# First attention of a two-layer block: one visit to the narrow tiling per row, two more key sums over pairs, the join of maxima one item later

### What does this kernel compute?

```python
# first attention: 32 heads of 32, 8 key heads (4 query heads share one); 512 queries, 1024 keys per batch entry
q = einsum(layernorm(x), wq); k = einsum(ctx, wk); v = einsum(ctx, wv)
scores = einsum('bhqd,bhkd->bhqk', q, k) / sqrt(32)
attn = softmax(scores)                       # float32
out = einsum('bhqk,bhkd->bhqd', attn, v)
x = x + out @ wo.T
# then a mixture-of-experts layer, a second attention (32 heads of 128) and a second mixture
```

### Which lines change?

Both key blocks of a row are multiplied with V in one call of `pv0`, after item 3 of the next row; `pair_sums` stay after items 5 and 13, where now no `pv0` stands. The key sums of rows 2 and 3 of group 6 and of rows 0 and 1 of group 7 go over pairs; the adding for group 6 is GpSimd's, that for group 7 VectorE's. The exp tiles have 12 rooms. `out0` comes one item later, and the maxima of a group are joined after the next group's second item of the stream (`JOIN0` 0 to 1).

```diff
-RX0, RE0 = 8, 11
+RX0, RM0, RE0 = 8, 11, 12
...
+                last0 = sb("last0", [P, 2 * T], F32, inner)
...
         def direct0(g, u):
-            return g == KV0 - 1 or (g == KV0 - 2 and u >= 2)
+            return g == KV0 - 1 and u >= 2
...
-            def pv0(g, u, i):
-                first, last = u == 0 and i == 0, u == UT - 1 and i == 1
+            def pv0(g, u):
+                first, last = u == 0, u == UT - 1
...
-                if first and direct0(g, u):
-                    pe.wait_ge(row0_out, g)
-                pe.wait_ge(exp0_done, chunk0(g, R0 - 1, u, i) + 4)
-                for j in range(R0):
-                    e = room0(g, j, u)[:, i * T:(i + 1) * T]
-                    mm = pe.matmul(ps[strip(j), OB0, :], v0[:, 2 * u + i, g * HD0:(g + 1) * HD0], e, start=first, stop=last, skip_group_check=True)
-                if direct0(g, u):
+                pe.wait_ge(exp0_done, chunk0(g, R0 - 1, u, 1) + 4)
+                for i in range(2):
                     for j in range(R0):
                         e = room0(g, j, u)[:, i * T:(i + 1) * T]
-                        mm = pe.matmul(ps[strip(j), RB0, :], ones0[:, :], e, start=first, stop=last, skip_group_check=True)
+                        mm = pe.matmul(ps[strip(j), OB0, :], v0[:, 2 * u + i, g * HD0:(g + 1) * HD0], e,
+                                       start=first and i == 0, stop=last and i == 1, skip_group_check=True)
+                if direct0(g, u):
+                    for i in range(2):
+                        for j in range(R0):
+                            e = room0(g, j, u)[:, i * T:(i + 1) * T]
+                            mm = pe.matmul(ps[strip(j), RB0, :], ones0[:, :], e, start=False, stop=last and i == 1, skip_group_check=True)
...
+            PAIR_AT, LATE_AT = 13, 5
...
-                    if g == KV0 - 2 and i == 13:
+                    if j == R0 - 1 and (g > 0 or u > 0):
+                        pv0(*((g, u - 1) if u > 0 else (g - 1, UT - 1)))
+                    if g < KV0 - 1 and i == PAIR_AT:
                         pair_sums(g, 0)
-                    if j % 2 == 1 and (g > 0 or u > 0):
-                        pv0(*((g, u - 1) if u > 0 else (g - 1, UT - 1)), j // 2)
-                    if g < KV0 - 2 and i == 13:
+                    if g > 0 and i == LATE_AT:
+                        pair_sums(g - 1, 1)
+                    if g == KV0 - 1 and i == PAIR_AT:
                         pair_sums(g, 0)
-                    if 0 < g < KV0 - 1 and i == 5:
-                        pair_sums(g - 1, 1)
-            for i in range(2):
-                pv0(KV0 - 1, UT - 1, i)
+            pv0(KV0 - 1, UT - 1)
...
-                    if g > 0 and i == 3:
+                    if g > 0 and i == 4:
                         out0(g - 1)
-                    if g > 0 and i == (3 if direct0(g - 1, UT - 1) else 6):
+                    if g > 0 and i == 6:
                         sums0(g - 1)
...
-                if g < KV0 - 2:
+                if g < KV0 - 1:
                     add_pair(g, 1)
...
-            JOIN0 = 0
+            JOIN0 = 1
...
-                    if g > 0 and i == GT - 1:
+                    if 0 < g < KV0 - 1 and i == GT - 1:
                         invert0(g - 1)
+            v.wait_ge(pair_used, pair0(KV0 - 1, 0))
+            v.sem_inc(dve_steps, 1)
+            for j in range(R0):
+                v.wait_ge(exp0_done, chunk0(KV0 - 1, j, 1, 1) + 4)
+                v.tensor_tensor(esum[:, j, :], room0(KV0 - 1, j, 0), room0(KV0 - 1, j, 1), ALU.add).then_inc(pair_added, 1)
+            invert0(KV0 - 2)
```

More of the change, by code:

```diff
@@ L181, in block_program @@
         with ExitStack() as part:
-            more0 = sb("more0", [P, RE0 - RX0, 2 * T], F32, part)
+            more0 = sb("more0", [P, RM0 - RX0, 2 * T], F32, part)
         k1h_odd = sb("k1h_odd", [P, S1], F32R)
@@ L431, in chunk0, with row_of @@
             return 2 * tile0(g, j, u) + i
-        def round0(g, u, i):
-            return g * C0 + 2 * u + i
+        def row_of(g, u):
+            return g * UT + u
         def room0(g, j, u):
@@ L440, in room0 @@
                 return ex[:, n, :]
-            return more0[:, n - RX0, :]
+            return more0[:, n - RX0, :] if n < RM0 else last0[:, :]
         def pair0(g, p):
@@ L689, in _ @@
                     load_g(G_WO0 + 3, rows(wo0, 3))
-            wait(pv0_done, round0(KV0 - 1, UT - 1, 1) + 1)
+            wait(pv0_done, row_of(KV0 - 1, UT - 1) + 1)
             load_ctx(1, 0)
@@ L1369, in exp0 @@
                     row, head = divmod(user, R0)
-                    sc.wait_ge(pv0_done, round0(*divmod(row, UT), 1) + 1)
+                    sc.wait_ge(pv0_done, row + 1)
                     if not direct0(*divmod(row, UT)):
@@ L1379, in out0 @@
             def out0(g):
-                sc.wait_ge(pv0_done, round0(g, UT - 1, 1) + 1)
+                sc.wait_ge(pv0_done, row_of(g, UT - 1) + 1)
                 sc.copy(act[:, g, :], ps[:, OB0, :]).then_inc(o0_free, 1)
```

### What did one profiled run look like?

One profiled execution on the slowest core, in us unless ns is written; L12 is line 12 of the kernel. 1 busy time (PEld: TensorE's weight loads), 2 busy tenths in 40 slices (PEclk: granted clock), 3 DMA queues, 4 the chain that ended last, 5 costly groups with the idle time before them and its releaser, 6 DMA issues.

```text
span 910.6 us, 11842 instructions; the slowest of 8 cores (902.8 to 910.6 us)
## 1 busy us (share of the span) xinstructions
PE 870.1 (96%) x4414; PEld 646.2 (71%) x4414; DVE 457.0 (50%) x690; ACT 434.4 (48%) x684; POOL 444.8 (49%) x211
## 2 busy tenths in 40 slices
PE   6999999999999999999999999987899999998987
PEld 6988865555555337888788888865688888887865
DVE  2447787777767403752404231164455555655653
ACT  3252166565656573413311142355475675665741
POOL 4734357675767413426343233536154664652645
PEclk9999999999999999999999999999899999999998
DMA  8675222211220025523622147698438648656352
GB/s 218 180 205 130 71 54 54 67 37 32 66 66 14 15 60 152 162 81 104 209 92 68 48 143 241 195 250 235 128 104 252 176 119 232 182 122 157 93 150 70
DMA packets 83353, 114.61 MB, mean 126 GB/s; under 512 B 20528, under 2 KB 42288, under 8 KB 83280
## 3 DMA queue, kind: packets, MB, share of 16 engines
q1 hardware_dynamic: 83296, 113.86, 44.9%
HBM read 92.58 MB, written 14.96 MB: 118 GB/s over the span
## 4 chain that ended last, share of the span: by engine, by line
PE 84%; DMA 3%; DVE 3%; SPq 3%; POOL 2%; issue 2%; ACT 2%; POOLq 0%; ACTq 0%; DVEq 0%
PE ps L817 18%; PE ps L819 18%; PE ps L818 18%; PE ps L957 7%; PE ps L978 7%; PE ps L922 6%; PE ps L946 4%; PE ps L994 3%; SPq L618 2%; DMA x<-in_wq_dram 1%; PE ps L982 1%; DMA graw_more<-in_wq_dram 1%; PE ps L880 1%; POOL xl L1548 1%; DVE nmp L1750 1%
## 5 line engine op out<-in xcount | busy, mean ns | idle before, releaser
L1548 POOL TENSOR_TENSOR gl<-graw,gh 128x1024 fp32r<-128x1024 f32 (+1 forms) x81 | 168.2, 2077 | 294.1 <-ACT gh L1303 294.1
L1736 DVE TENSOR_REDUCE half<-ps 128x1 f32<-128x512 f32 x256 | 161.8, 683 | 58.7 <-PE ps L922 58.5
L1303 ACT ACTIVATE gh<-graw 128x1024 fp32r<-128x1024 f32 (+1 forms) x82 | 76.6, 934 | 202.7 <-PE ps L819 181.9
L1376 ACT ACTIVATE ex<-ps 128x512 f32<-128x512 f32 x190 | 100.3, 605 | 61.2 <-PE ps L957 60.8
L922 PE MATMUL ps<-kp,qp 96*128 96x512 f32 x256 | 106.2, 415 | 3.4 <-DVE half L1736 3.3
L957 PE MATMUL ps<-qp,kp 98*128 98x512 f32 x256 | 103.9, 425 | 0.9 <-ACT ex L1376 0.6
L1666 DVE TENSOR_TENSOR pl<-ps,ph 128x512 fp32r<-128x512 f32 x96 | 65.5, 686 | 72.1 <-ACT ph L1303 72.1
L1303 ACT ACTIVATE ph<-ps 128x512 fp32r<-128x512 f32 x96 | 57.3, 598 | 88.7 <-PE ps L946 88.7
L922 PEld LDWEIGHTS ps<-kp,qp 96*128 96x128 f32 x256 | 79.3, 310 | 17.2 <-DVE half L1736 9.0
L957 PEld LDWEIGHTS ps<-qp,kp 98*128 98x128 f32 x256 | 48.0, 191 | 54.4 <-ACT ex L1376 26.8
L1863 DVE TENSOR_REDUCE nmax<-ps 128x1 f32<-128x1536 f32 x32 | 56.2, 1757 | 51.9 <-PE ps L819 51.8
(11 more groups left out here) (248 smaller groups left out, 1971.6 us busy)
## 6 DMA issues: line engine op xcount, KB each, us to landing
graw<-in_wq_dram SPq DMA_DIRECT2D x24, 512.0 KB, 5.0
graw<-in_wo_dram SPq DMA_DIRECT2D x24, 512.0 KB, 4.7
craw<-in_ctxT_dram SPq DMA_DIRECT2D x15, 512.0 KB, 4.7
graw<-in_w_kv_dram SPq DMA_DIRECT2D x24, 256.0 KB, 2.8
qp<-qh SPq DMA_DIRECT2D x64, 64.0 KB, 2.0
graw<-in_wbase_dram SPq DMA_DIRECT2D x8, 512.0 KB, 3.4
graw<-in_w_kv_dram SPq DMA_DIRECT2D x8, 512.0 KB, 4.1
x<-in_wq_dram SPq DMA_DIRECT2D x8, 512.0 KB, 4.4
```

Of the source, the lines that this page charges most:

```text
L1303: return sc.activation(o, i, ACT.Copy, scale=scale)
L1376: sc.activation(room0(g, j, u)[:, i * T:(i + 1) * T], ps[:, st_bank(c), :], ACT.Exp).then_inc(exp0_done, 1)
L1548: return po.tensor_tensor(o, i, h.bitcast(F32), ALU.subtract)
L1736: v.tensor_reduce(half0[:, g % 2, j, t, half:half + 1], ps[:, item_bank(g, k), :], X, ALU.max).then_inc(mx0_done, 1)
```

### How long did it take before?

| | |
|---|---|
| median of 3 runs | 912.72 us (912.45 to 1009.93) |
| the profiled execution | 912.38 us, its span 910.6 us (core 0, the slowest; the eight cores 902.8 to 910.6) |
| TensorE busy | 870.1 us (96%), mean granted clock 0.991 |
| VectorE, ScalarE, GpSimd busy | 457.0, 434.4, 444.8 us |
| first attention's score tiles (L957) | 256, started from 112.8 to 338.1 us |
| 202 to 230 us: busy of 28 us | TensorE 27.31, VectorE 21.00, ScalarE 16.76, GpSimd 18.61, clock 1.00 |
| the same, 230 to 258 us | 27.34, 19.20, 15.68, 16.98, clock 0.94 |
| waits, 118 to 344 us: VectorE's maxima for TensorE (L922) | 47.6 us |
| waits, the same: TensorE for VectorE's maxima | 8.0 us (weight loads) and 3.3 us (matmuls) |

### What happened to the run time?

The edit saved 1.1% of the run time.

The changed kernel takes 901.77 us (median of 6 runs, 901.1 to 902.89), beside 912.59 us for the kernel before: ratio 0.9889, 95% interval 0.9872 to 0.9906. The ratio is that of the fast runs alone: two of the six runs of the kernel before were slow ones of over 1000 us, and the other four have a median of 912.03 us. That is 10.1 us less (912.03 x 0.0111), between 8.6 and 11.7.

What follows compares the result with a forecast made beforehand. TensorE's own time per row was taken to bound the first attention. Switches 5.3 plus sums 3.5 less runs of maxima 5 plus join 3.5 gave about 7 us less: 905.5 us, range 900.5 to 911.5.

Steps and rivals of the forecast that it cites:

- TensorE sets the pace: First attention: TensorE, busy 27.3 of 28 us, sets the pace, so its own time per row is what counts.
- Switches, 16 times 0.33 us, 5.3 us: First attention's narrow matmul visits: 63 become 47, each saving 0.33 us for going narrow and back, 5.3 us saved.
- Runs of eight maxima, 17 rows at 0.3 us, 5 us given back: Rows without a sum in their middle: seventh and eighth maxima wait about 0.3 us for VectorE, 17 rows, 5 us lost.
- Two more sums over pairs, 3.5 us: Key sums: directly summed rows go from six to two, eight blocks fewer, four added for two pairs; 3.5 us saved.
- The join, 0.6 us in six groups, 3.5 us: Join of a group's maxima: falls just before a 2 us visit, better hidden, 0.6 us in six groups, 3.5 us saved.
- In the last group little changes: Last group of the first attention: ScalarE's exps bind as much as TensorE, so little changes.
- The strongest way to a slower kernel: Long visit starves VectorE: 0.8 us lost per row instead of 0.3, the join on top, kernel ends at 916 us.

### Why was the prediction right in its direction and range, and which terms were off?

The forecast was 905.5 us, 7 us less, within 900.5 to 911.5. The kernel took 901.8 us, and the ratio 0.9889 makes it 10.1 us less. The stage that changed, from the first score tile of the first attention to the first wide matmul behind its last narrow one, went from 229.3 to 220.8 us, 8.5 us less. A visit below is an unbroken run of narrow matmuls, a distance is that from the start of one visit to the start of the next, and a block is the four narrow matmuls of one key block.

**The main cause.** Most of the time came from VectorE's join of a group's maxima no longer stopping TensorE. Before, TensorE lost 1.43 us at that point in each of five groups (a distance of 4.5 us instead of 3.08), 7.2 us in all; in the changed kernel the distance there, 3.94 us, is that of any other row with a sum in its middle. Two parts of the change did this together. Moving the join one item later in the kernel before, and nothing else, took the loss from 1.43 to 0.82 us and the stage from 229.3 to 226.3 us. The rest went with the merged visit, 1.86 us long, under which VectorE is held without anybody waiting: with two visits per row, the copy of the products an item earlier and everything else as changed, the distance had its 0.83 us extra again, 4.1 us in five groups, of which the shorter runs of maxima, less their switches, gave 1.5 back, and the stage was 223.5 us instead of 220.8. With the merged visits kept and only the join put back by an item, 0.40 us in each of five groups returned.

**TensorE sets the pace: right, but for the long runs.** Where VectorE was not held, two items took before what their matmuls and one switch take, 3.08 us, and what the stage lost the kernel lost too: 8.5 us in the stage, 8.4 in the median core's span. In the changed kernel's runs of eight maxima VectorE sets the pace.

**Switches, 16 times 0.33 us, 5.3 us: right in price, but worth nothing net.** The traces have 62 visits before and 46 now (the prediction said 63 and 47, since the last two run together), and the difference is 16. In groups 1 to 5 six visits instead of eight save 0.66 us a group.

**Runs of eight maxima, 17 rows at 0.3 us, 5 us given back: mechanism right, size off per row.** It is 0.48 us a row (6.31 against 5.83 us), in 12 full rows, 5.8 us: a row late in group 6 or in group 7 has no such stream. Ahead of the first visit another 0.5 us goes: it comes 9.86 us after the first score tile, where the 7.47 of before and two more items (1.88) make 9.35. The wait also begins with the fifth maximum and not with the seventh, although VectorE's pace was read a little too slow: maxima in a run start 0.60 us apart, and 2.48 us for four, 0.62 each, counts the tail of the last. With maxima over 256 columns the rows fell to 5.81 us and the kernel to 0.9832 of before. So per group merging saves 0.66 us of switches and gives 0.96 us back; as a saving of switches alone it is a small loss.

**Two more sums over pairs, 3.5 us: right.** With those rows summed directly the stage was 2.7 us longer, where four blocks less two switches make 2.8.

**The join, 0.6 us in six groups, 3.5 us: this term was mis-sized, and it is the step that failed.** I took the length of one subtraction (2.81 us) and guessed its effect, instead of reading the distance between visits at each join. That reads 1.43 us in five groups, 7.2 us, twice the term. The join that I did read, the one of 2.81 us at the end of group 6, is the one that cost nothing: no maxima follow it, and the distances around it are 2.69 us on either side. Group by group the account closes: 29.50 (a group before) less 1.43 less 0.66 plus 0.96 is 28.37 us, the measured time of a group, so five groups give 5.7 us.

**In the last group little changes: nearly so, but it hid a loss.** From the start of the visit after item 5 of group 6 to the end of the stage it took 48.0 us before and takes 44.6 now, 3.4 us less, where four blocks and three switches would give 4.5. What is missing, 1.1 us, is new waits, since TensorE now gets there before its inputs. A line from the waits of the changed kernel, 118 to 344 us (total, times, longest):

```profile
PEld ps L958 <- DMA qp<-max0s: 1.3, 1, 1.3
```

and the key sums over group 6's second pair, from its timeline of all engines:

```profile
316.01 1.92 PE L997 MATMUL ps<-esum,ones 128*32 128x512 f32 x16 [0.48 <-POOL esum L1598]
```

The weights of group 7's first score tile wait for the round trip of its joined maxima through DRAM; part of that wait is hidden, and the distance there is 4.52 us, 0.6 more than its matmuls and one switch. The key sums of group 6 wait 0.48 us for GpSimd, which now adds that pair too, and the distance ahead of them is 3.52 us instead of 2.98. Two more distances are 0.1 us longer each than their matmuls and one switch, and one wait of 0.34 us for ScalarE, which the kernel before had in group 7, is gone. Together that is 1.0 us.

**The sum.** With what the runs show, the terms are 5.3 for switches, 3.5 for sums, 7.2 for the join, less 6.3 for the runs of eight and 1.1 for the new waits: 8.6 us, where the stage lost 8.5. The forecast had 7.3. It was 3.7 us short at the join and 2.4 us too hopeful at the runs and the waits, so that it came as near as it did is in part luck. The twelfth room for exp tiles and, with merged visits, the later copy of the products were not run by themselves; the account closes without a term for either.

**The strongest way to a slower kernel, VectorE starved by the long visit and 0.8 us lost in each row:** it did begin, with 0.48 us, but the join did not come on top of it.

**Why the subtraction holds VectorE.** In the kernel before it lasts 0.175 us in the first two joins, where GpSimd was not adding, and up to 2.81 us in the others. In the traces of all eight kernels every subtraction that met a sum of GpSimd ended within 0.04 us of that sum's end, wherever it had begun: moved one item later it lasted 1.2 us instead of 1.8 and ended with the sum again. No run took GpSimd's sums away. The Trainium skill, "SBUF — State Buffer", section "Who interferes with whom", says that a VectorE instruction with two SBUF inputs contends with a GpSimd instruction that reads SBUF, and that the one that comes second is blocked in full. The trace agrees: 1.79 us, ending at 218.05 where GpSimd's add ended at 218.02. The maxima themselves, reductions out of PSUM, went on at 0.60 us from start to start beside the adds.

**Why a switch costs time.** The Trainium skill, "TensorEngine Tiling (Array Packing)", section "Key Properties", says that changing the tiling mode drains the engine. The rows show a cost of that kind, though not what TensorE does meanwhile: 0.22 us around a visit and 0.11 at the first wide matmul after it, whether the visit holds one block of V or two.

### What carries over to other kernels?

When visits that cost a switch are merged, look first at who drains the banks of the stream between them: here VectorE needs 0.60 us where TensorE gives one in 0.47, three banks cover four in a row but not eight, and the switch saved (0.33 us) was lost again (0.48). The merged visit paid because something else, a hold of VectorE of one to three microseconds, could be put under it. To price a rare stall, list the distances between equal events over the whole stage and read the outliers, rather than the duration of one instruction.

### What did the runs show of the hardware that I had not expected?

A subtraction of 16 numbers per partition on VectorE lasts 0.175 us alone and 0.4 to 1.9 us where it begins inside GpSimd's two-input add of 1024 columns (2.39 us): it is held to the end of that add. Where two adds follow each other without a gap it is held through both, in five of the eight traces. At the end of group 6 of the kernel before it began at 305.36 us, in an add of 303.42 to 305.80; the next add ran from 305.76 to 308.14, and the subtraction ended at 308.17, after 2.81 us.

A matmul that waits for VectorE can show as a longer matmul and not as idle time: 0.46 to 0.58 us instead of 0.40. TensorE's idle time before L923 is 0.1 us in the changed kernel, while 12 rows lose 0.48 us each.

A maximum over 512 columns lasts 0.68 us, and in a run the next starts 0.60 us after it. Over 256 columns it lasts 0.43 us; the 0.47 us between starts is then TensorE's pace, with pauses of 0.05 us on VectorE. Two that were held back behind a join start 0.33 us apart, so half the columns take little more than half the time.
